# Mixture of experts: weights reloaded on their last reader, rows two experts behind

## The edit

The load of an expert is split in two. `reload_weights` fills a buffer again when gate and up products (`m_gu`) and the low part (`m_dlo`) of the expert that had it are done. `load_rows` still waits for the scaled output. In the order of issue, the weights of expert n + 2 stand ahead of the rows of expert n. The first pass loads 8 experts' rows and the weights of experts 9 and 10; the last 8 experts are written out, since the last two have no weights to issue.

```diff
--- before.py
+++ after.py
@@ -64,6 +64,7 @@
 BEGUN = 5
 WITH_HI = 1 + 2 * KT
 RING = 8
+ROWS_BEHIND = 2
 
 
 
@@ -361,20 +362,33 @@
             sp.wait_ge(s_x2_stored, 16 * B)
             sp.wait_ge(s_scatter, 16 * TOPK * B)
 
-            def load_expert(n, e, k, first):
-                if not first:
+            def load_rows(n, e, k, reuse):
+
+                if reuse:
                     scaled = sp.snap(nth(n - RING, 2, 2))
                     until(sp, m_y, scaled)
                 sp.dma_start(rows[k][:, :], routed_e[e][:, 0:D]).then_inc(s_rows[k], 16)
                 sp.dma_start(pair[k][:, :], pair_of(e)).then_inc(s_rows[k], 16)
-                if not first:
-                    load_weights(e, k)
+
+            def reload_weights(n, e, k):
+
+                until(sp, m_gu, sp.snap(n - RING))
+                until(sp, m_dlo, sp.snap(n - RING))
+                load_weights(e, k)
 
             for n in range(1, RING + 1):
-                load_expert(n, n - 1, n - 1, True)
-            with sp.Fori(1, E // RING) as j:
+                load_rows(n, n - 1, n - 1, False)
+            for n in range(RING + 1, RING + 1 + ROWS_BEHIND):
+                reload_weights(n, n - 1, (n - 1) % RING)
+            with sp.Fori(1, E // RING - 1) as j:
                 for k in range(RING):
-                    load_expert(j * RING + (k + 1), sp.snap(j * RING + k), k, False)
+                    first = j * RING + k
+                    reload_weights(first + 1 + ROWS_BEHIND, sp.snap(first + ROWS_BEHIND), (k + ROWS_BEHIND) % RING)
+                    load_rows(first + 1, sp.snap(first), k, True)
+            for n in range(E - RING + 1, E + 1):
+                if n + ROWS_BEHIND <= E:
+                    reload_weights(n + ROWS_BEHIND, n + ROWS_BEHIND - 1, (n + ROWS_BEHIND - 1) % RING)
+                load_rows(n, n - 1, (n - 1) % RING, True)
             for half_ in range(2):
                 sp.wait_ge(s_added[half_], 16 * E)
```

## The computation

```python
buf = jnp.zeros((E * CAP + 1, h), xf.dtype).at[dest].set(xf[slot_token])
xb = buf[:E * CAP].reshape(E, CAP, h)                # 64 experts, 128 slots, 512
gate = jnp.einsum('ech,ehf->ecf', xb, w_gate)        # f = 192
up = jnp.einsum('ech,ehf->ecf', xb, w_up)
hmid = jax.nn.silu(gate) * up
yb = jnp.einsum('ecf,efh->ech', hmid, w_down).reshape(E * CAP, h)
...
slot_out = yb[dest] * topk_w.reshape(-1)[:, None].astype(yb.dtype)
out = jnp.zeros((T, h), yb.dtype).at[slot_token].add(slot_out)
```

## Baseline

| | us |
|---|---|
| median of 3 runs | 1897.45 |
| lowest, highest run | 1893.74, 1900.19 |
| profiled execution, its time | 1889.02 |
| profiled execution, its span | 1887.1 |
| PE busy in the span | 1704.6 (90%) |
| DVE busy | 1257.1 (67%) |
| ACT busy | 925.7 (49%) |
| POOL busy | 655.9 (35%) |

### Profiler output for the unedited kernel

One profiled execution on the slowest core, in us unless ns is written; L12 is line 12 of the kernel. 1 busy time (PEld: TensorE's weight loads), 2 busy tenths in 40 slices (PEclk: granted clock), 3 DMA queues, 4 the chain that ended last, 5 costly groups with the idle time before them and its releaser, 6 DMA issues.

```text
span 1887.1 us, 32163 instructions
## 1 busy us (share of the span) xinstructions
PE 1704.6 (90%) x9064; PEld 1198.7 (64%) x9128; DVE 1257.1 (67%) x3200; ACT 925.7 (49%) x2737; POOL 655.9 (35%) x628
## 2 busy tenths in 40 slices
PE   3999999999999999999999999999973877878785
PEld 2677777777677777777677777777652555555453
DVE  7677777777777777777777777777752443344343
ACT  3456555555566555555566555555541333333332
POOL 4113333332333333323233333323232444444446
PEclk8999999999999999999999999999985999989998
DMA  9802222211110010000000010000054899999994
GB/s 363 320 23 106 103 87 87 82 68 57 42 36 24 23 35 26 28 22 22 22 22 22 22 39 25 25 22 22 17 155 102 225 255 254 261 246 262 236 260 71
DMA packets 128448, 194.42 MB, mean 103 GB/s; under 512 B 35397, under 2 KB 68549, under 8 KB 128424
## 3 DMA queue, kind: packets, MB, share of 16 engines
q1 hardware_dynamic: 89512, 156.27, 25.9%
q0 software_dynamic: 38912, 37.87, 10.1%
HBM read 126.61 MB, written 130.29 MB: 136 GB/s over the span
## 4 chain that ended last, share of the span: by engine, by line
PE 68%; DMA 20%; issue 5%; DVE 4%; ACT 1%; POOL 1%; POOLq 0%; SPq 0%; DVEq 0%
PE bank L404 34%; DMA out<-x,slots 19%; PE bank L415 9%; PE bank L432 6%; PE bank L424 5%; PE bank L387 4%; PE bank L410 3%; DVE kbd L1002 2%; PE bank L440 2%; PE bank L567 1%; PE bank L418 1%; PE bank L392 1%; PE bank L494 1%; DMA routed<-row,slots 1%; POOL routed L1230 1%
## 5 line engine op out<-in xcount | busy, mean ns | idle before, releaser
L1230 POOL DMA_INDIRECT routed<-row,slots x256 | 271.1, 1059 | 283.9 <-DVE chosen_before L931 210.4
L680 ACT ACTIVATE probs<-bank,small 128x128 f32<-128x128 f32 x1024 | 321.6, 422 | 45.3 <-DVE small L896 44.5
L1311 POOL DMA_INDIRECT out<-x,slots x128 | 200.1, 1564 | 236.7 <-DMA out<-x,slots 190.3
L1222 POOL TENSOR_TENSOR small<-small,half 128x1 f32<-128x1 f32 x96 | 53.8, 561 | 575.5 <-DVE small L851 575.5
L896 DVE TENSOR_REDUCE small<-bank 128x4 f32<-128x512 f32 x256 | 171.1, 688 | 54.4 <-PE bank L418 47.3
L680 ACT ACTIVATION_READ_ACCUMULATOR probs<-bank,small 128x1 f32 x512 | 152.6, 302 | 0.0
L424 PEld LDWEIGHTS bank<-idf,probs 128*128 128x128 f32 x1024 | 119.1, 141 | 51.2 <-issue 27.9
L415 PE MATMUL bank<-kbd,qT 128*128 128x512 f32 x256 | 135.9, 612 | 6.7 <-DVE kbd L1002 6.7
L424 PE MATMUL bank<-idf,probs 128*128 128x128 f32 x1024 | 138.3, 273 | 2.2 <-DVE probs L1062 1.4
L667 ACT ACTIVATE probsT<-bank 128x512 f32<-128x512 f32 x256 | 137.3, 635 | 3.5
L432 PEld LDWEIGHTS bank<-xv,probsT 128*128 128x128 f32 x1024 | 121.7, 192 | 11.1 <-issue 10.3
(11 more groups left out here) (249 smaller groups left out, 4027.4 us busy)
## 6 DMA issues: line engine op xcount, KB each, us to landing
w_gate_up<-in_w_gate SPq DMA_DIRECT2D x64, 384.0 KB, 4.5
w_gate_up<-in_w_up SPq DMA_DIRECT2D x64, 384.0 KB, 5.7
w_down<-in_w_down SPq DMA_DIRECT2D x64, 384.0 KB, 6.8
routed<-empty_row SPq DMA_DIRECT2D x4, 5120.0 KB, 21.8
x_in<-in_x SPq DMA_DIRECT2D x32, 256.0 KB, 2.9
ctx_sb<-in_ctxT_in SPq DMA_DIRECT2D x32, 256.0 KB, 2.9
x_res<-in_x SPq DMA_DIRECT2D x32, 256.0 KB, 2.6
out<-x SPq DMA_DIRECT2D x32, 256.0 KB, 2.0
```

The costliest lines, as they stand in the source:

```text
L680: last = act.activation(probs[:, g, j * P:(j + 1) * P], bank[:, b, j * P:(j + 1) * P], ACT.Exp, bias=negmax[:, h:h + 1], **({"accum_out": ...
L1230: pool.indirect_dma_start(routed, bass.IndirectOffsetOnAxis(ap=slots[:, k:k + 1], axis=0), row[:, :], None, bounds_check=SLOTS - 1, oob_is ...
L1311: pool.indirect_dma_start(out.rearrange("b p (h c) -> (b p h) c", h=2), bass.IndirectOffsetOnAxis(ap=place_of[k % 2][:, half_:half_ + 1], ...
```

## Expected

The prediction took the 16 DMA engines and a chain of accumulating stores to bound the routed experts. Nothing changed mid-loop; gains at the ends summed to 3 to 4 us, giving 1893.5 us, between 1883 and 1902 us.

## On the chip

About level: a run takes 0.45% more time than it did.

| | before | after |
|---|---|---|
| median, us | 1896.93 | 1904.99 |
| lowest to highest of 15 runs, us | 1889.14 to 1901.58 | 1899.21 to 1908.29 |
| profiled execution, span, us | 1887.1 | 1897.0 |

The ratio is 1.0045, with a 95% interval of 1.0032 to 1.0058: the change makes the kernel slower by 8 us.

The account below looks back on a forecast made before the run.

Parts of the forecast that it names:

- The step that failed: In the expert loop: rows come some 2 us later, have several experts of slack; nothing in the store chain waited for weights.
- DMA as the limit: Routed experts, last 435 us: the 16 DMA engines are the limit, share 1.00 between 1600 and 1700 us; no byte removed.
- each load keeps its place in the rhythm: In the expert loop: each load moves two experts ahead and is issued within about 0.3 us of its old place.
- The gain at the ends: Expert start and tail: two loads fit in early, two last chain steps lose theirs; 4.1 us, perhaps only 2.8 us.
- The way to the other side: Expert stores: early loads and rows behind weights slow each of 60 by 0.15 us, giving 1906 us; chance of slower 0.13.
- the mirror image: Expert stores: as easily they gain a start over the burst of loads, and the same amount is won.

## Afterwards

### Why the prediction was wrong

It was forecast that nothing would change beyond 0.3%, with 3 to 4 us won and 1893.5 us as the likeliest time, between 1883 and 1902 us. The kernel took 1904.99 us, 8 us more (ratio 1.0045, interval 1.0032 to 1.0058).

In one step, that of one expert, SyncE loads 1152 KB of weights and 256 KB of rows, and GpSimd adds the scaled output to `out` by two accumulating stores, one for each half. The change moves the weights' release from the scaled output to the low part right behind it, and puts the rows behind the weights in the order of issue.

**The main cause is the place of the rows behind the weights.** With the change kept and only the rows issued at the scaled output again, ahead of the weights, the kernel took 1890.4 us (0.9966 of the kernel before, 0.9948 to 0.9984). The weights leave 1.70 us behind the scaled output in both, so that the place of the rows alone is worth 0.8%. With the rows issued at the late moment too but ahead of the weights, it took 1895.1 us, as before (1.0006). The same swap in the kernel without the lead moved the ratio from 1.0016 to 1.0075.

**The step that failed** is the one that dismissed the rows: "only the rows come some 2 us later, and they have several experts of slack." The slack is real: the rows come 3.1 us later and land 5.6 us after issue and not 2.6 us, and still no product waits for them. But the argument looked at who waits for the rows, and put at nothing what the moved 256 KB do to the other traffic. Instead each of the first 54 steps took 7.02 us, against 6.79 us. The time is set by accumulating stores, each behind the same half of the expert before, which run on the same DMA engines as the loads. In the one profiled execution of each kernel, between 1480 and 1800 us, the first-half stores took 6.05 us in the mean, against 5.92 us, and the next one started 0.90 us behind the landing, against 0.88 us. The second-half stores were not longer (5.67 us, against 5.94 us).

How the place of the rows lengthens the step is not shown. In one step of the kernel after, nothing was issued for 1.7 us behind the scaled output, the DMA share fell to 0.11, and then the weights left within 0.02 us of a store that took 9.01 us; for 2.8 us of that only packets of the weights started. But 8 of 91 stores started with the weights, against 2 of 94 before and 6 of 91 with the rows first at the late moment (1898.5 us), which is too few to tell apart.

**How much the loads can do to the stores** was shown by the swap of weights and rows in the kernel before: 1981.8 us, 4.4% slower. It sends the rows back and also brings the weights forward, to 0.18 us behind the scaled output. There every burst of weights left 0.3 us behind a store, the stores had a median of 7.5 us and the DMA share fell to 0.76. With the weights still first but everything released some 1.5 us later, the kernel took 1910.1 us. So most of the 4.4% is the price of weights that leave with a store, and not of rows behind weights.

**DMA as the limit** was read too literally. A share of 1.00 between 1600 and 1700 us was taken to mean that rearranging the loads changes nothing in the middle. The share depends on when the loads and stores are issued: from 1500 to 1800 us the share was 0.99 before, 0.96 with the change and 0.76 with the swap, on the same bytes for each expert.

**That each load keeps its place in the rhythm** was right for the weights: they are issued 1.70 us behind the scaled output, against 1.29 us, 0.4 us later where 0.3 us was said. The late moment by itself, with rows first and no lead, measured 1.0016 (0.9996 to 1.0037), at most a small part of the loss.

**The gain at the ends** was forecast as 3 to 4 us. In the two traces it is there: the DMA share of the start rose from 0.42 to 0.74, with the first store 0.9 us earlier, and the last nine steps take 2.2 us less together. The lead measured -0.3% with the rows last (1.0075 to 1.0045, -6 us) and -0.1% with the rows first (1.0016 to 1.0006, -2 us); both pairs of intervals overlap, so that a gain of a few microseconds is likely with the rows last and not shown with the rows first.

**The way to the other side** was named in the prediction: two early loads and rows queued behind weights make the stores slower by 0.15 us on each of 60, 1906 us. Its time is what came, and of its two causes the rows queued behind weights: the first 54 steps each took 0.23 us more, less 3 us won at the two ends. It was given a chance of 0.13 because it was set against the mirror image ("as easily the stores gain a start"); there was no row for either.

What stays open: whether the harm of rows last comes from the gap ahead of the weights or from the rows' packets behind them. The gap alone isn't enough: with the rows first at the late moment nothing is issued for 1.6 us behind the scaled output either, and those kernels took 1895.1 us with the lead and 1898.5 us without it. But the weights then also left 1.05 us later than with the rows last, so that the moment of the weights against the stores isn't separated from the rows' packets. A lead of one with everything at the scaled output took 1899.4 us (1.0000 to 1.0042), where 1895 us was expected; why isn't known.

### What to carry to other kernels

When a chain of dependent transfers shares the DMA engines with bulk loads, the order and the moment of the loads matter, also of loads that no one waits for. In this kernel it was best to put the small load first, at the event that also releases the transfer of the chain, and the bulk 1.7 us behind it: that was worth 0.3% against the kernel before. The small load behind the bulk cost 0.4 to 0.8%, and bulk that left together with a transfer of the chain 4.4%. Try both where a load is moved; asking who waits for it isn't enough. A DMA share of 1.00 shows that there is no gap now, and not that there will be none when the loads are moved.

### What the runs showed of the hardware

A GpSimd store with accumulation (128 rows, 1 KB each) took 3.8 us at the end of the kernel, where only the other half's store was beside it, a mean of 4.6 to 6.3 us when 1152 KB of loads were issued 2 us behind its start, and a mean of 7.5 to 8.3 us, up to 9.0 us, when they were issued together with it.

Such a store lands with the end of the burst. With the weights first at the scaled output, 34 of the 37 stores that started with the weights landed within 0.3 us of the last of them, before or behind it. In the store of 9.0 us none of its packets started for 2.8 us, while 244 of SyncE's queue did; in the 4.6 us behind that both queues' packets started (276 and 421). The Trainium skill, page DMA: Bandwidth & Descriptors, section Queues, rings and completion order, has the DMA engines go round-robin between the queues that they have work for, packet by packet. The 4.6 us agree with it. In the 2.8 us either the store had no packet ready or the turns were not even; no run here shows which.
